# A routed mixture of experts on one core: an instruction order for each engine, the mean on VectorE, a shorter prefix count, and expert lists read four entries at a time

## The edit

The stage order `ORDER` gives way to one written list for each engine, where the group stages are split finer and the tile work is cut into parts: `tu` turns a tile, `fa` and `fb` are the halves of its first product, `sp` the second; `ev`, `ra`, `rb` are ScalarE's copies and ReLUs, `wc` and `yb` VectorE's weight copy and result, `sn` and `rt` GpSimd's scatters of group rows and of results. The mean over a sample is taken by VectorE from the transposed rows, in place of a product with a sampling matrix on TensorE ahead of the transpose; all four rows of a token group are normalised by ScalarE where VectorE did half. The count of earlier tokens per expert takes a scan along the free axis on VectorE and two matmuls, where it took six. The two constants of the list that differ only by a factor become one, the list is laid out with rows and experts apart, and it is read by loads that fill four registers at once, on four engines. PSUM banks of the tile results alternate from the start. The style weights have semaphores of their own, and ScalarE's function tables are loaded by explicit instructions. Not shown below: those last points, renamed functions whose bodies stay, and the rest of the order lists.

```diff
-STATS, NORM, CENTRE, SPREAD, MIX, CHOOSE, PLACE, LIST = range(8)
-GATE_A, GATE_B = 8, 9
-BEGINS = (0, 3, 6, 9, 13, 17, 21, 25)
-ORDER = sorted((BEGINS[g] + s, g, s) for g in range(GROUPS) for s in range(LIST + 1 if g in LISTED else LIST))
-ORDER = [(g, s) for _, g, s in ORDER] + [(0, GATE_A), (0, GATE_B)]
-
-ALONE = 36
-
-SHARED = len(ORDER) - ALONE
+PE_ORDER = """
+hp0 hp1 hp2 hp3 tr0 hp4 tr1 lg0 bk0 tr2 bk1 ps0 tr3 lg1 ps1 bk2 lg2 ps2 bk3 lg3 tr4 ps3 tu0 tu1 fa0 tu2 fb0 fa1 tu3 lg4 fb1 sp0
+fa2 bk4 fb2 sp1 tu4 fa3 tr5 fb3 sp2 tu5 fa4 sp3 fb4 tu6 ps4 fa5 sp4 fb5 tu7 fa6 fb6 sp5 tu8 fa7 sp6 fb7 fa8 fb8 sp7 tu9 sp8 tu10
+fa9 lg5 fb9 tu11 bk5 fa10 tr6 fb10 sp9 tu12 fa11 ps5 fb11 sp10 tu13 fa12 sp11 fb12 tu14 fa13 fb13 sp12 tu15 fa14 sp13 fb14 tu16
...
+ACT_ORDER = """
+hs1 sd0 hs2 sd1 za0 hs3 tb0 za1 so0 sq0 tb1 sd2 sd3 sd4 sx0 sq1 sx1 za2 za3 rw0 rw1 sq2 sx2 sq3 rw2 sx3 rw3 za4 sq4 sx4 ev0 sd5
...
+DVE_ORDER = """
+oh0 hs0 st0 st1 rs0 st2 rs1 st3 ce0 st4 gm0 vt0 ce1 mx0 vt1 rs2 rs3 mx1 ch0 ce2 pl0 vt2 ce3 ch1 mx2 pl1 vt3 li0 ch2 mx3 pl2 wc0
+wc1 wc2 wc3 rs4 ch3 ce4 pl3 vt4 st5 mx4 wc4 rs5 li1 yb0 wc5 wc6 yb1 ch4 yb2 wc7 ce5 yb3 wc8 pl4 yb4 wc9 vt5 wc10 yb5 st6 yb6 wc11
...
+POOL_ORDER = """
+sn0 sn1 sn2 sn3 sn4 sn5 sn6 sn7 sn8 sn9 sn10 sn11 sn12 sn13 sn14 sn15 sn16 sn17 sn18 sn19 sn20 sn21 sn22 sn23 sn24 sn25 sn26 sn27
+sn28 sn29 sn30 sn31 sn32 sn33 sn34 sn35 sn36 sn37 sn38 sn39 rt0 rt1 rt2 rt3 rt4 sn40 sn41 sn42 sn43 sn44 sn45 sn46 sn47 rt5 rt6
+rt7 rt8 rt9 sn48 sn49 sn50 sn51 sn52 sn53 sn54 sn55 rt10 rt11 rt12 rt13 sn56 sn57 sn58 sn59 sn60 sn61 sn62 sn63 rt14 rt15 rt16
...
+LEAD, QUAD = 3, 4
+SLOTS = -(-(NT + LEAD) // QUAD) * QUAD
...
+def begins_quad(i):
+    return i == 0 or (i + LEAD) % QUAD == 0
+
+
+def quad(i):
+    first = (i + LEAD) // QUAD * QUAD
+    return slice(first, first + QUAD)
...
-        M = sb("M", [P, 2, GT, E])
-        base = sb("base", [P, GROUPS + 1, E])
+        M = sb("M", [P, 2, E, GT])
+        run = sb("run", [P, 2, E, GT])
+        again = sb("again", [P, E, GT])
...
-        tile_i = sb("tile_i", [P, PHASES, 3], i32)
-        tile_of = sb("tile_of", [1, NT, 3], i32)
-        row_of, bias_of, expert_of = (tile_of[:, :, n] for n in range(3))
+        tile_i = sb("tile_i", [P, PHASES, 2], i32)
+        tile_of = sb("tile_of", [1, 2, SLOTS], i32)
...
+            at_row = {}
+
             def load(i):
-                k = i % IN_RING
-                r = sp.value_load(row_of[0:1, i:i + 1], min_val=0, max_val=TABLE_ROWS - P)
+                if begins_quad(i):
+                    at_row.update(zip(range(quad(i).start, quad(i).stop), nc.values_load_multi_w_load_instructions(
+                        tile_of[0:1, 0, quad(i)], engines=[mybir.EngineType.SP], min_val=0, max_val=TABLE_ROWS - P)[1]))
                 if i >= IN_RING:
-                    sp.wait_ge(loaded[k], 16 * (i // IN_RING))
-                sp.dma_start(tile_in[:, i, :], rows[bass.ds(r, P), :]).then_inc(loaded[k], 16)
+                    sp.wait_ge(loaded[i % IN_RING], 16 * (i // IN_RING))
+                sp.dma_start(tile_in[:, i, :], rows[bass.ds(at_row.pop(i + LEAD), P), :]).then_inc(loaded[i % IN_RING], 16)
...
-                sp.dma_start(tile_of[:, new, :], tile_i[new, p, :]).then_inc(tiles_ready, 16)
-                sp.wait_ge(tiles_ready, 16 * (p + 1))
+                for f in range(2):
+                    sp.dma_start(tile_of[:, f, new.start + LEAD:new.stop + LEAD], tile_i[new, p, f:f + 1]).then_inc(tiles_ready, 16)
+                sp.wait_ge(tiles_ready, 32 * (p + 1))
...
-            todo = TOPK * GROUPS * GT
-            for s in range(SENDS_AHEAD):
-                send(s)
-            for i in range(NT):
-                give_back(i)
-                at_send = SENDS_AHEAD + SENDS_A_RETURN * i
-                for s in range(min(at_send, todo), min(at_send + SENDS_A_RETURN, todo)):
-                    send(s)
+            do = {"sn": send, "rt": give_back}
+            for unit in POOL_ORDER.split():
+                do[unit[:2]](int(unit[2:]))
...
-                elif s == NORM:
-                    act.wait_ge(rstd_ready, g + 1)
-                    for i in range(GT // 2, GT):
-                        last = act.activation(z[:, n, i, :], X[:, g, i, :], ACT.Identity, scale=rstd[:, g, i:i + 1], bias=mrstd[:, g, i:i + 1])
-                    last.then_inc(z_act, 1)
...
-                biases[i] = act.value_load(bias_of[0:1, i:i + 1], min_val=0, max_val=(E - 1) * FC)
...
+                    act.wait_ge(tiles_ready, 32 * (phase_of(i) + 1))
+                at_expert.update(zip(range(quad(i).start, quad(i).stop), nc.values_load_multi_w_load_instructions(
+                    tile_of[0:1, 1, quad(i)], engines=[mybir.EngineType.Activation], min_val=0, max_val=(E - 1) * FF)[1]))
...
+            def relu(i, half):
+                w = at_expert[i + LEAD]
+                act.wait_ge(hid_ps, 2 * i + 1 + half)
+                for c in (2 * half, 2 * half + 1):
+                    last = act.activation(hid[:, i % 2, c, :], pHid(i, c), ACT.Relu, bias=B1[:, bass.ds(w // P + c, 1)])
+                last.then_inc(hid_sb, 1)
...
+            def centre(g):
+                n = g % 2
+                dve.wait_ge(zT_ps, g + 1)
+                if g >= 2:
+                    dve.wait_ge(sq_ready, g - 1)
+                settle(V.tensor_reduce(zsum[:, n, 0, :], of_sample(pZ), AX.XY, ALU.add))
+                settle(V.tensor_scalar(zsum[:, n, 1, :], zsum[:, n, 0, :], 1.0 / T, None, ALU.mult))
+                V.tensor_tensor(by_sample(zc[:, n, :]), by_sample(pZ), spread(zsum[:, n, 1, :]), ALU.subtract).then_inc(zc_ready, 1)
...
+                settle(V.tensor_tensor(by_sample(hT[:, n, :]), by_sample(zc[:, n, :]), spread(A[:, n, 1, :]), ALU.mult))
...
+                settle(V.tensor_tensor(M[:, n, :, :].rearrange("p e i -> p i e"), mk[:, n, 0, :, :], mk[:, n, 1, :, :], ALU.add))
+                flat = lambda ap: ap.rearrange("p e i -> p (e i)")
+                V.tensor_tensor_scan(flat(run[:, n, :, :]), flat(again[:, :, :]), flat(M[:, n, :, :]), 0.0, ALU.mult, ALU.add).then_inc(m_ready, 1)
+
+            def places(g):
+                n = g % 2
+                dve.wait_ge(pos_ps, g + 1)
+                settle(V.tensor_tensor(base[:, g + 1, :, :], pP.rearrange("p (a e) -> p a e", e=E), over(base[:, g, 1, :], 2), ALU.add))
+                settle(V.tensor_tensor(nth[:, :, :], run[:, n, :, :], base[:, g + 1, 0, :].rearrange("p (e a) -> p e a", a=1).to_broadcast([P, E, GT]), ALU.add))
+                row = nth[:, :, :].rearrange("p (a e) i -> p a i e", a=1).to_broadcast([P, TOPK, GT, E])
+                settle(V.tensor_tensor(prod[:, :, :, :], mk[:, n, :, :, :], row, ALU.mult))
+                with nc.allow_low_precision(reason="sums of whole numbers below 2 ** 24 are exact in fp32, and as integers"):
...
-                V.tensor_scalar(tile_i[:, p, 1:2], tile_no[:, 1:2], float(FC), None, ALU.mult)
-                V.tensor_scalar(tile_i[:, p, 2:3], tile_no[:, 1:2], float(FF), None, ALU.mult).then_inc(list_ready, 1)
...
-                w = experts[i] = dve.value_load(expert_of[0:1, i:i + 1], min_val=0, max_val=(E - 1) * FF)
...
+                if begins_quad(i):
+                    at_expert.update(zip(range(quad(i).start, quad(i).stop), nc.values_load_multi_w_load_instructions(
+                        tile_of[0:1, 1, quad(i)], engines=[mybir.EngineType.DVE], min_val=0, max_val=(E - 1) * FF)[1]))
                 if i >= 4:
                     dve.wait_ge(hid_ps, 2 * i - 6)
-                V.tensor_copy(w1_tile[:, i % 4, :], W1[:, bass.ds(w, FF)]).then_inc(w1_sb, 1)
...
+            def turn_z(g):
+                if g == 0:
+                    pe.wait_ge(ident_ready, 1)
+                else:
+                    pe.wait_ge(zc_ready, g)
+                pe.wait_ge(z_ready, g + 1)
+                for i in range(GT):
+                    last = nc.tensor.transpose(pZ[:, P * i:P * (i + 1)], z[:, g % 2, i, :], ident[:, :])
+                last.then_inc(zT_ps, 1)
...
+            def positions(g):
+                if g == 0:
+                    pe.wait_ge(lower_ready, 1)
+                    pe.wait_ge(ones_ready, 1)
+                pe.wait_ge(m_ready, g + 1)
+                mm(pP[:, 0:E], lower[:, :], run[:, g % 2, :, GT - 1], start=True, stop=True)
+                mm(pP[:, E:2 * E], ones[:, :], run[:, g % 2, :, GT - 1], start=True, stop=True).then_inc(pos_ps, 1)
...
                 if i == SHARED:
-                    pe.wait_ge(zc_ready, GROUPS)
+                    pe.wait_ge(place_ready, GROUPS)
...
+            def first_product(i, half):
+                if i == SHARED and half == 0:
+                    pe.wait_ge(zc_ready, GROUPS)
                     pe.wait_ge(rows_ready, TOPK * GROUPS)
...
+                if half == 0:
+                    pe.wait_ge(w1_sb, i + 1)
+                    pe.wait_ge(x_sb, i + 1)
+                if used_before(i) >= 0:
```

(243 more changed lines are left out.)

377 lines of the change are left out of this document (106 added, 271 removed).

## The computation

```python
# D, E, FF, TOPK = 128, 8, 512, 2; x: (128, 32, 128) float32
mu, var = x.mean(-1, keepdims=True), x.var(-1, keepdims=True)
h = (x - mu) * rsqrt(var + 1e-05) * ln_g + ln_b          # per token
m_t, v_t = h.mean(1, keepdims=True), h.var(1, keepdims=True)   # over a sample's 32 tokens
h_norm = (h - m_t) * rsqrt(v_t + 1e-08)
se = subj_emb[subject_ids]
hyp = relu(se @ hyp_w1 + hyp_b1) @ hyp_w2 + hyp_b2
sty = relu(hyp @ sty_w1 + sty_b1) @ sty_w2 + sty_b2
gamma, beta = split(sty, 2)
h = h_norm * (softplus(gamma) + 1e-08)[:, None, :] + beta[:, None, :]
h_flat = h.reshape(-1, D)                                # 4096 tokens
probs = softmax(h_flat @ router_w)
gates, idx = top_k(probs, TOPK); gates = gates / gates.sum(-1)
combine = zeros((N, E)).at[arange(N)[:, None], idx].add(gates)
hid = relu(einsum('nd,edf->nef', h_flat, exp_w1) + exp_b1)
eout = einsum('nef,efd->ned', hid, exp_w2) + exp_b2
return x + einsum('ned,ne->nd', eout, combine).reshape(x.shape)
```

## Where the time went without the edit

| | before |
|---|---|
| median of 3 executions | 366.32 us (365.68 to 371.69) |
| the profiled execution | 367.81 us, span 366.0 us |
| mean granted TensorE clock | 0.87 |
| busy: TensorE, VectorE, ScalarE, GpSimd | 227.0, 139.8, 145.1, 136.2 us |

### Profiler output for the unedited kernel

The page is one execution under the profiler, slowest core; times in us unless marked ns, Lnnn a source line. Parts: engine busy times, 40 slices in busy tenths (PEclk is TensorE's granted clock), DMA queues, the critical chain, the costliest instruction groups (busy, mean ns, idle before and its releaser), DMA issues.

```text
span 366.0 us, 6551 instructions
## 1 busy us (share of the span) xinstructions
PE 227.0 (62%) x1508; PEld 213.0 (58%) x1508; DVE 139.8 (38%) x584; ACT 145.1 (40%) x458; POOL 136.2 (37%) x158
## 2 busy tenths in 40 slices
PE   2517363673785776447675179225999999999300
PEld 1416252563685765436575178225999999999200
DVE  2263637357412244324331224203333333333087
ACT  1452211120333234222342126013677777777164
POOL 4000736267116412720027203772455555555300
PEclk9999999999998789958888568755999999999855
DMA  6991101221122100112101000122233310011296
GB/s 152 326 317 29 43 22 51 60 67 44 44 67 71 40 7 8 59 44 60 37 8 55 24 2 22 51 65 64 71 97 87 97 40 29 25 36 34 79 349 265
DMA packets 25283, 27.88 MB, mean 76 GB/s; under 512 B 5586, under 2 KB 16916, under 8 KB 25247
## 3 DMA queue, kind: packets, MB, share of 16 engines
q1 hardware_dynamic: 20383, 18.82, 17.2%
q0 software_dynamic: 4320, 8.43, 6.9%
q10 hardware_dynamic: 544, 0.22, 0.3%
HBM read 15.94 MB, written 11.97 MB: 76 GB/s over the span
## 4 chain that ended last, share of the span: by engine, by line
PE 54%; DVE 13%; another core or an unknown queue 12%; issue 9%; ACT 5%; DMA 3%; SPq 2%; DVEq 1%; ACTq 0%; POOL 0%; POOLq 0%
PE ps L741 18%; PE ps L727 18%; PE ps L670 4%; PE ps L689 3%; PE ps L707 3%; PE ps L716 2%; DMA W<-results 2%; PE ps L694 2%; PE ps L679 1%; ACT z L383 1%; DVE y L620 1%; DVE X L637 1%; DVE hT L530 1%; PE ps L704 1%
## 5 line engine op out<-in xcount | busy, mean ns | idle before, releaser
L328 POOL DMA_INDIRECT rows<-H,place x64 | 62.4, 975 | 130.3 <-DVE place L552 112.9
L425 ACT ACTIVATE hid<-ps,B 128x128 f32<-128x128 f32 x284 | 83.0, 368 | 47.6 <-remote 25.3
L741 PE MATMUL ps<-W,hid 128*128 x568 | 87.7, 305 | 19.9 <-issue 14.8
L335 POOL DMA_INDIRECT results<-y,tile_in x71 | 70.0, 986 | 75.8 <-DVE y L620 69.7
L727 PE MATMUL ps<-xT,w_tile 128*128 128x128 f32 x568 | 86.7, 302 | 16.4 <-ACT hid L425 13.5
L741 PEld LDWEIGHTS ps<-W,hid 128*128 128x128 f32 x568 | 80.6, 219 | 22.2 <-issue 22.2
L727 PEld LDWEIGHTS ps<-xT,w_tile 128*128 128x128 f32 x568 | 79.6, 216 | 17.8 <-issue 12.3
L620 DVE TENSOR_TENSOR y<-ps,B 128x128 f32<-128x128 f32 x71 | 20.7, 292 | 132.1 <-PE ps L741 70.0
L609 DVE COPY w_tile<-W 128x512 f32 x71 | 31.3, 440 | 35.5 <-PE ps L727 26.8
L689 PE MATMUL ps<-w_router,hT 128*128 128x8 f32 x64 | 13.1, 334 | 42.2 <-DVE hT L530 30.5
L689 PEld LDWEIGHTS ps<-w_router,hT 128*128 128x128 f32 x64 | 12.6, 293 | 44.8 <-issue 44.8
(11 more groups left out here) (128 smaller groups left out, 165.7 us busy)
## 6 DMA issues: line engine op xcount, KB each, us to landing
tile_in<-rows SPq DMA_DIRECT2D x71, 64.5 KB
W<-results SPq DMA_DIRECT2D x16, 256.0 KB, 5.5
X<-in_x_dram SPq DMA_DIRECT2D x8, 256.0 KB, 3.4
W<-in_L_cond_exp_w_dram SPq DMA_DIRECT2D x1, 2048.0 KB, 11.7
out_dram<-X SPq DMA_DIRECT2D x8, 256.0 KB, 4.1
results<-y,tile_in POOLq DMA_INDIRECT x71
rows<-H,place POOLq DMA_INDIRECT x64
rows<-filling SPq DMA_DIRECT2D x8, 64.5 KB
```

The costliest lines, as they stand in the source:

```text
L328: pool.indirect_dma_start(out=rows[:, :], out_offset=bass.IndirectOffsetOnAxis(ap=place[:, g, k, i:i + 1], axis=0), in_=H[:, k, g, i, :], ...
L335: pool.indirect_dma_start(out=results[:, :], out_offset=bass.IndirectOffsetOnAxis(ap=tile_in[:, i, D:D + 1].bitcast(i32), axis=0), in_=y[: ...
L425: last = act.activation(hid[:, j % 2, c, :], pHid(j, c), ACT.Relu, bias=B1[:, bass.ds(b + c, 1)])
L741: last = mm(pY(i), hid[:, i % 2, c, :], W2[:, bass.ds(w + c * D, D)], start=(c == 0), stop=(c == FC - 1))
```

## Forecast, written ahead of the run

It took TensorE to bound the last stretch, and the serial group chain and unnamed pauses to hold back the rest; 68 + 86 + 82 + 25 gave 261 us, plus 7 us for stalls 268 us, range 245 to 303 us.

## On the chip

The edit saved 8.0% of the run time.

| | before | after |
|---|---|---|
| median | 368.53 us (365.68 to 371.69) | 339.51 us (335.88 to 341.25) |
| ratio | | 0.9199, 95% interval 0.9147 to 0.925 |
| span of the profiled execution | 366.0 us | 335.4 us |
| first tile turned, last tile turned | 92.8, 336.3 us | 66.0, 303.8 us |
| mean granted TensorE clock | 0.87 | 0.865 |

The kernel is 8% faster where 27% was forecast: the forecast was 268 us, at most 303 us. Lines of the changed kernel that answer to rows shown ahead of the prediction come first: the first tile (timeline), then 66 to 224 us by groups, then the waits of that stretch.

A forecast was written before the change was run, and what follows sets the result against it.

The forecast's parts named there:

- sum of 261 us: Whole kernel: first tile 68 us, next 28 tiles and groups 4 to 7 86, 43 tiles 82, end 25.
- 7 us for stalls: Whole kernel: allowance for stalls that remain, added to 261 us to give 268 us.
- First tile at 68 us: Start: first row tile turned after four groups, near 25 + 4 x 11, at 68 us instead of 92.8 us.
- forecast 11 to 12 us: Group chain: a group takes some 11 to 12 us instead of 15.4 us, the larger gain from overlapping neighbours.
- The pauses: Middle: most of VectorE's 46.9 us without named releaser goes, as list reads fall to a quarter and tiles have slack.
- 28 tiles at 2.5 us and 16 us for groups 4 to 7, together 86 us: Middle, behind the first tile: 2.5 us a tile for lower clock and group work, plus 16 us; 86 us.
- 43 tiles at 1.9 us, 82 us: Last stretch, bound by TensorE: 43 tiles at the earlier pace of 1.9 us each, 82 us.
- 25 us behind the last results scatter: End: from the last result's scatter to the kernel's end, 25 us, unchanged.
- The strongest way to end slower: Middle: fixed orders make engines wait, four-entry loads stall as long; middle keeps 158 us, total 378 us; slower: 0.02.

## Afterwards

### Why the prediction was wrong

The main cause: GpSimd issues indirect scatters back to back, 1.27 us from start to start, and through such a run TensorE's semaphore increments (the counts that tell the other engines that a product is done) reach them late, by 1 us to as much as 22.8 us. The changed kernel keeps these runs (87 gaps under 1.4 us, before 76), so most of the pauses stay: TensorE had a late increment pending for 69.2 of 335.4 us, before for 50.6 of 366.0 us. With a short GpSimd memset between all scatters, and nothing else, the changed kernel took 288.24 us instead of 339.51 us, though GpSimd did 63.9 us more work. That run shows the cause; how the increments are held stays open.

The forecast's sum of 261 us, to which it added 7 us for stalls, compares with the profile's 335.4 us term by term: first tile 66.0 for 68 us, the 28 tiles behind it 120.7 for 86 us, the last 43 tiles to the last results scatter 124.3 for 82 us, the end 24.4 for 25 us.

- **First tile at 68 us: right.** It came at 66.0 us, from 92.8 us. The first group's rows had their places at 28.4 instead of 36.3 us, and each of the next three groups took 12.0 us instead of 15.3, inside the forecast 11 to 12 us. Which part of the change did it was not tested. This is 26.8 of the 31 us that the profile gained.
- **The pauses: the step that failed.** The prediction saw pauses of 46.9 us on VectorE with no named releaser, laid them to each tile's reads of its expert from the list in the stretches where GpSimd's scatters run dense, and let "most of the 46.9 us" go because reads fall to a quarter. It had the place right and the cause wrong. A read takes 0.3 us, for one entry or four, in the dense stretches too (at most 0.7 us). With the reads put back to one entry each the kernel took 341.5 us against 339.5 us, ratios 0.9192 and 0.9199 to the kernel before. What is late is TensorE's increment: a half product was over at 192.2 us, its increment came at 198.1 us and its ReLU started at 198.3 us; a transpose was over at 208.7 us, its increment came at 218.7 us.
- **28 tiles at 2.5 us and 16 us for groups 4 to 7, together 86 us: missed by 34.7 us through the pauses.** The 28 tiles behind the first took 120.7 us (66.0 to 186.7), and 32 took 157.6 us. With all scatters spaced the same 28 tiles took 80.4 us (61.1 to 141.5), inside the forecast 86 us. So the order on the engines did what was expected of it, and the pauses took the rest.
- **The granted clock** of 0.77 from 66 to 224 us goes with the pauses: with all scatters spaced it is 0.98 from 61 to 180 us.
- **43 tiles at 1.9 us, 82 us: mis-sized, 124.3 us.** The last pause runs to 219 us, well into them (tiles 28 to 32 took 36.9 us, with all scatters spaced 13.2 us); and the mixed order of half products makes a tile 2.10 us. With the plain order from tile 40 on it was 1.95 us. The kernel's time did not move with that (339.1 us), nor much with all scatters spaced (287.5 against 288.2 us), where GpSimd's results set the end. This term was too small even without pauses: with all scatters spaced the last 43 tiles took 98.0 us to be turned, 8.2 us of it between tiles 40 and 41, mostly for a load, and the last results scatter came 23.9 us after the last turn, at least in part the price of the spacing.
- **25 us behind the last results scatter: right**, 24.4 us.
- **The strongest way to end slower** (stalls as long in spite of fewer reads, 378 us) foresaw the long middle, though not its cause, and its time did not follow from it: with the first tile kept at 68 us it comes to 68 + 158 + 82 + 25 + 12 = 345 us, near what was measured. It was held for unlikely and lay outside the forecast range.

With a longer memset between its first 84 scatters the kernel before took 356.8 us instead of 370.6 us, and the changed kernel with the same memset up to its last group scatter 317.6 us. So with like spacing the change is worth 39 us, without it 29 us: part of its gain was given back to pauses. The kernel before was not run with all scatters spaced, so what the change is worth with no pause in either is not shown. The result scatters lag more in the changed kernel, too: GpSimd's list puts the last 8 group scatters before the results of tiles 14 and on, so it waits 14.8 us for the last places and then runs 21 scatters unbroken.

The Trainium skill, "DMA: Bandwidth & Descriptors", section "SWDGE vs HWDGE vs iDMA", says that for a DMA issued by GpSimd the descriptors are computed there and written to rings in SBUF. A run of scatters would then be a run of such writes. The traces show the lateness end with the run, which fits, but no run here shows the path. The Trainium skill's page "SBUF — State Buffer", section "Who interferes with whom", says a DMA never contends with a compute engine, and tells of VectorE holding up GpSimd's descriptors. Here scatters kept their 1.27 us while TensorE's increments, and once VectorE's, were late, by up to 22.8 us in one case. The page names no such case, and the measurement decides. Not tried, and open: whether it is the rate of issue or the number of scatters in flight that counts, and by which path the increments are held.

### What to carry to other kernels

When several engines stop at once and the profile names no releaser, look at what runs through the pause: compare the end of the producer with the time of its semaphore increment before blaming the instruction that stands ahead of the waiting one. Runs of eight and more indirect scatters from GpSimd beside a semaphore-driven TensorE pipeline were dear here each time; spread them (here 1.7 us apart instead of 1.27 us) even at the price of empty work. Judge a reordering only after that, since the pauses otherwise hide what it is worth.

### What the runs showed of the hardware that was not expected

- Increments of TensorE's semaphores came late in runs of GpSimd scatters 1.27 us apart, one by 22.8 us (195.6 to 218.45 us); VectorE's by up to 4.7 us. None of ScalarE's on record came over 1 us late. With starts 1.67 us or more apart there were none on any engine.
- The held increments come in the order of TensorE's instructions, across its semaphores: those of products and transposes over at 192.2, 193.8, 194.7 and 195.6 us came at 198.08, 198.79, 204.41 and 218.45 us, and four more by 218.70 us. The same order shows in the changed kernel with the last run unspaced, from 215.5 to 223.5 us.
- In the kernel before, runs of six to eight up to 89 us, with no tile work beside them, made nothing late. Beside tile work one run of six (107.8 to 114.2 us) did and the next (117.3 to 123.8 us) did not. In the changed kernel a run of fifteen ahead of the first tile (30.4 to 48.1 us) held VectorE's increments, and a run of eight (53.8 to 62.8 us) held none.
- A register load of four list entries took 0.31 us on ScalarE, of one 0.28 us.
